# First edge pass of a graph network: the sum of both ends made by GpSimd instead of VectorE

**Profile.** One profiled execution on the slowest core, in us unless ns is written; L12 is line 12 of the kernel. 1 busy time (PEld: TensorE's weight loads), 2 busy tenths in 40 slices (PEclk: granted clock), 3 DMA queues, 4 the chain that ended last, 5 costly groups with the idle time before them and its releaser, 6 DMA issues. The chain is left out here.

```text
span 12288.6 us, 199456 instructions
## 1 busy us (share of the span) xinstructions
PE 8804.4 (72%) x51550; PEld 7108.9 (58%) x51550; DVE 8290.3 (67%) x20853; ACT 5972.8 (49%) x14810; POOL 6303.5 (51%) x5659
## 2 busy tenths in 40 slices
PE   2478888888888888817774444458888888888866
PEld 1256666666666666616663333346666666666656
DVE  3278887788787777767783333347777777777754
ACT  0167777777777777600000000026666666666642
POOL 0077777777777777718881000024554545444420
PEclk7589999999999999958885555569999999999988
DMA  1133333333333333425551000024444444444443
GB/s 34 49 95 105 105 105 104 104 105 107 104 105 105 104 104 104 104 92 173 174 171 38 16 18 12 18 61 143 146 145 143 146 143 146 144 144 143 146 123 107
DMA packets 1025152, 1301.80 MB, mean 106 GB/s; under 512 B 356442, under 2 KB 662016, under 8 KB 1024516
## 3 DMA queue, kind: packets, MB, share of 16 engines
q1 hardware_dynamic: 773636, 838.93, 21.5%
q0 software_dynamic: 251136, 459.61, 15.5%
HBM read 830.83 MB, written 467.10 MB: 106 GB/s over the span
## 5 line engine op out<-in xcount | busy, mean ns | idle before, releaser
L1461 POOL DMA_INDIRECT conv_src<-conv_table,conv_pair x1872 | 1821.9, 973 | 1833.1 <-DVE conv_prod L1621 1288.3
L1549 ACT ACTIVATE conv_scaled<-conv_onehot,conv_pair 128x128 f32<-128x128 f32 x5592 | 1659.2, 387 | 1267.5 <-DVE conv_onehot L1587 1211.4
L573 POOL DMA_INDIRECT att_dstg<-dst_table,att_rec x1680 | 1807.6, 1076 | 512.2 <-issue 511.0
L573 POOL DMA_INDIRECT att_srcg<-src_table,att_rec x1680 | 1757.4, 1046 | 529.5 <-issue 502.8
L632 PE MATMUL att_banks<-att_ident,att_ch 128*128 128x128 f32 (+1 forms) x5004 | 721.8, 282 | 756.3 <-ACT att_chT L721 756.3
L632 PEld LDWEIGHTS att_banks<-att_ident,att_ch 128*128 128x128 f32 (+1 forms) x5004 | 558.1, 139 | 966.4 <-ACT att_chT L721 855.2
L1491 PE MATMUL conv_banks<-conv_w_last,conv_hid 64*128 64x224 f32 x1858 | 631.2, 421 | 637.6 <-DVE conv_prod L1621 636.9
L1504 PE MATMUL conv_banks<-conv_prod,conv_onehot 128*128 128x192 f32 x3712 | 1073.4, 373 | 0.0
L1086 PE MATMUL attend_banks<-attend_wm,attend_onehot 128*128 128x168 f32 x4160 | 755.0, 351 | 393.1 <-POOL attend_wm L1067 213.0
L645 PE MATMUL att_banks<-att_w_b,att_chT 128*128 128x224 f32 x3328 | 1020.6, 389 | 0.0
L1631 DVE SCALAR_TENSOR_TENSOR conv_acc<-conv_acc,conv_keep,conv_banks 128x320 f32<-128x320 f32 x1856 | 894.3, 505 | 119.3 <-PE conv_banks L1513 118.5
(11 more groups left out here) (339 smaller groups left out, 22903.7 us busy)
## 6 DMA issues: line engine op xcount, KB each, us to landing
agg<-conv_acc SPq DMA_DIRECT2D x928, 288.0 KB, 2.8
attend_msg<-messages SPq DMA_DIRECT2D x520, 320.0 KB, 3.1
messages<-att_msg SPq DMA_DIRECT2D x416, 320.0 KB
conv_pair<-in_conv_rec SPq DMA_DIRECT2D x944, 70.0 KB, 2.0
att_es<-in_att_es SPq DMA_DIRECT2D x212, 256.0 KB
conv_src<-conv_table,conv_pair POOLq DMA_INDIRECT x1872
out_row<-agg SPq DMA_DIRECT2D x14, 2016.0 KB, 10.1
att_srcg<-src_table,att_rec POOLq DMA_INDIRECT x1680
```

Of the source, the lines that this page charges most:

```text
L573: g.indirect_dma_start(out=rows[slot][:, u, :], out_offset=None, in_=table[:, :], in_offset=bass.IndirectOffsetOnAxis(ap=rec[q][:, UNIT * ...
L1461: g.indirect_dma_start(out=src[q][:, u, 0, :], out_offset=None, in_=x_table[:, :], in_offset=bass.IndirectOffsetOnAxis(ap=ends[q][:, u // ...
L1549: last = s.activation(scaled[h][:, u, d, :], onehot[h][:, u, :], ACT.Copy, scale=geo[q][:, u // 2, u % 2, PLANE_AT[d]:PLANE_AT[d] + 1])
```

**Starting point.**

| what | value |
|---|---|
| median time of 3 runs | 12288.87 us (12284.63 to 12299.44) |
| the profiled execution: its own time, its span | 12290.52 us, 12288.6 us |
| granted TensorE clock, mean of the span | 0.848 |
| PE, PEld busy over the span | 8804.4 us (72%), 7108.9 us (58%) |
| DVE, ACT, POOL busy over the span | 8290.3 us (67%), 5972.8 us (49%), 6303.5 us (51%) |
| from 3500 to 5000 us, inside the pass: PE, PEld busy | 1246.90 us, 979.25 us |
| the same stretch: DVE, ACT, POOL busy | 1193.01 us, 1065.23 us, 1165.90 us |
| the same stretch: granted clock, DMA share | 0.95, 0.39 |

**Task.**

```python
# s, v: the normalised node rows
src_s = s @ msrc_ws;            src_v = einsum('nud,uk->nkd', v, msrc_wv)
dst_s = s @ mdst_ws + mdst_bs;  dst_v = einsum('nud,uk->nkd', v, mdst_wv)
ms = src_s[edge_src] + dst_s[edge_dst]          # the sum of both ends
mv = src_v[edge_src] + dst_v[edge_dst]
w1, w2, w3, w4, w5 = split(mlp(edge_scalars))   # weights of the edge
Y1 = SQ3 * rhat                                 # direction of the edge
ds = concat([w1 * ms, w4 * (einsum('eud,ed->eu', mv, Y1) / SQ3)])
dv = concat([(w2 * ms)[:, :, None] * Y1, w3 * mv, w5 * cross(mv, Y1) / SQ2])
ls, lv = linear(ds, dv)     # message of 160 features and logits of 8 heads per edge
```

**Change tried.** GpSimd makes the sum of both ends, one 128x160 instruction for each tile, in place of VectorE's one 128x640 instruction for each unit. In the loop the sum of tile u of the unit before stands behind the two gathers of tile u. The buffer `m` becomes two buffers in turn. Ahead of a unit's gathers GpSimd now also waits until the gathers of the unit before have all landed and until VectorE has finished the products of two units before that one. The sums of the first three units stand ahead of the loop. VectorE waits for `madd_done` in place of the gathers.

```diff
--- before.py
+++ after.py
@@ -458,7 +458,7 @@
         hid = [a.sb(f"hid{n}", [P, UNIT * P]) for n in range(2)]
         gsq = a.sb("gsq", [P, ITER, D])
         glen, glog = a.sb("glen", [P, ITER]), a.sb("glog", [P, ITER])
-        m = a.sb("m", [P, UNIT, FEAT])
+        m = [a.sb(f"m{h}", [P, UNIT, FEAT]) for h in range(2)]
         wS = a.sb("wS", [P, UNIT, WN])
         p0, p1, p2 = (a.sb(n, [P, UNIT, V, D]) for n in ("p0", "p1", "p2"))
         dot = a.sb("dot", [P, UNIT, V])
@@ -563,25 +563,42 @@
                 g.memset(rows3[:, :, :], 0.0)
                 g.memset(ones3[:, :], 1.0).then_inc(zeroed, 1)
 
-                def gather(k, slot, h, q, turn):
+                def sum_ends(u, slot, b):
+                    return g.tensor_tensor(m[b][:, u, :], srcg[slot][:, u, :], dstg[slot][:, u, :], ALU.add)
+
+                def gather(k, slot, h, q, turn, before=None):
 
                     hold(pool, pool_passed, (rec_landed[q], 16 * (turn + 1)))
-                    if not isinstance(k, int):
+                    if before is not None:
                         hold(pool, pool_passed, (madd_done, k - 3))
+                        hold(pool, pool_passed, (ends_landed[(slot - 1) % 4], 16 * 2 * UNIT * (before + 1)))
+                        hold(pool, pool_passed, (prod_done, k - 2))
                     for u in range(UNIT):
                         for rows, table, col in ((srcg, src_table, 0), (dstg, dst_table, 1)):
                             g.indirect_dma_start(out=rows[slot][:, u, :], out_offset=None, in_=table[:, :],
                                                  in_offset=bass.IndirectOffsetOnAxis(
                                                      ap=rec[q][:, UNIT * h + u, col:col + 1], axis=0))\
                                 .then_inc(ends_landed[slot], 16)
+                        if before is not None:
+                            last = sum_ends(u, (slot - 1) % 4, 1 - h)
+                    if before is not None:
+                        last.then_inc(madd_done, 1)
 
                 for k in range(4):
                     gather(k, k, k % 2, k // 2, 0)
+                for k in range(3):
+                    pool.wait_ge(ends_landed[k], 16 * 2 * UNIT)
+                    if k == 2:
+                        pool.wait_ge(prod_done, 1)
+                    for u in range(UNIT):
+                        last = sum_ends(u, k, k % 2)
+                    last.then_inc(madd_done, 1)
                 with pool.Fori(0, TURNS) as i:
                     for q in range(4):
                         it = 4 * i + q
                         for h in range(2):
-                            gather(2 * it + 4 + h, (2 * q + h) % 4, h, (q + 2) % 4, i + (q + 2) // 4)
+                            gather(2 * it + 4 + h, (2 * q + h) % 4, h, (q + 2) % 4, i + (q + 2) // 4,
+                                   2 * i + (2 * q + h + 3) // 4)
                 for slot in range(4):
                     pool.wait_ge(ends_landed[slot], 16 * 2 * UNIT * (ATT_ITERS // 2 + 1))
 
@@ -811,13 +828,11 @@
                     at_least(dve, h_done, 2 * g)
                     v.tensor_tensor(xn[:, :, :], xb[:, :, :], rs[:, :, :], ALU.mult).then_inc(xn_done, 1)
 
-                def endpoints(k, slot, turn, q, h):
-
-                    dve.wait_ge(ends_landed[slot], 16 * 2 * UNIT * (turn + 1))
+                def endpoints(k, q, h):
+
                     at_least(dve, prod_done, k)
-                    v.tensor_tensor(m[:, :, :], srcg[slot][:, :, :], dstg[slot][:, :, :], ALU.add).then_inc(madd_done, 1)
                     dve.wait_ge(madd_done, k + 1)
-                    mv = m[:, :, S:FEAT].rearrange("p u (c d) -> p u c d", d=D)
+                    mv = m[h][:, :, S:FEAT].rearrange("p u (c d) -> p u c d", d=D)
                     y = yx[q][:, UNIT * h:UNIT * h + UNIT, :]
                     v.tensor_tensor(p0[:, :, :, :], mv, bc(y[:, :, 0:3], 2, V), ALU.mult).then_inc(p_done, 1)
                     v.tensor_tensor(p1[:, :, :, :], mv, bc(y[:, :, 1:4], 2, V), ALU.mult)
@@ -838,9 +853,9 @@
                     dve.wait_ge(wev_done, 2 * k + 2)
                     v.tensor_tensor(ch[h][:, :, 0:C3].rearrange("p u (a c) -> p u a c", a=2),
                                     wS[:, :, 0:C3].rearrange("p u (a c) -> p u a c", a=2),
-                                    bc(m[:, :, 0:S], 2, 2), ALU.mult)
+                                    bc(m[h][:, :, 0:S], 2, 2), ALU.mult)
                     v.tensor_tensor(ch[h][:, :, C3:C4].rearrange("p u (c d) -> p u c d", d=D),
-                                    m[:, :, S:FEAT].rearrange("p u (c d) -> p u c d", d=D),
+                                    m[h][:, :, S:FEAT].rearrange("p u (c d) -> p u c d", d=D),
                                     bc(wS[:, :, 2 * S:2 * S + V], 3, D), ALU.mult)
                     v.tensor_tensor(ch[h][:, :, C4:C5], dot[:, :, :], wS[:, :, 2 * S + V:2 * S + 2 * V], ALU.mult)
                     dve.wait_ge(cross_done, k + 1)
@@ -877,23 +892,21 @@
                     normalise(g)
                     directions(g, g)
                 for k in range(2):
-                    endpoints(k, k, 0, 0, k)
+                    endpoints(k, 0, k)
                     products(k)
                     weigh(k, k)
                 with dve.Fori(0, TURNS) as i:
                     for q in range(4):
                         it, k = 4 * i + q, 8 * i + 2 * q
                         coming = (q + 1) % 4
-                        turns = [2 * i + (2 * q + 2 + h) // 4 for h in range(2)]
-                        slots = [(2 * q + 2 + h) % 4 for h in range(2)]
                         lengths(it + 2, (q + 2) % 4, i + (q + 2) // 4)
-                        endpoints(k + 2, slots[0], turns[0], coming, 0)
+                        endpoints(k + 2, coming, 0)
                         normalise(it + 2)
                         products(k + 2)
                         directions(it + 2, (q + 2) % 4)
                         finish(k, 0, it, q)
                         weigh(k + 2, 0)
-                        endpoints(k + 3, slots[1], turns[1], coming, 1)
+                        endpoints(k + 3, coming, 1)
                         products(k + 3)
                         weigh(k + 3, 1)
                         finish(k + 1, 1, it, q)
```

**After the run.** New time over old: 1.110, so slower.

The changed kernel takes 13647.2 us (13643.65 to 13666.48) against 12299.13 us (12284.63 to 12315.47): ratio 1.110, 95% interval 1.1088 to 1.1112, 1348 us slower.

The account below looks back on a forecast made before the run. GpSimd was taken as the limit of the edge pass; sums of 1.8 us and a landing wait of 1.1 us made 2.9 us a unit, about 1,200 us in 416 units, giving 13,480 us (12,950 to 14,000).

Parts of the forecast that it names:

- The limit: Edge pass: GpSimd never rests, 2995 of 3000 us in gathers and issue gaps; taking 0.83 us from VectorE frees no limit.
- The sums: Edge pass, GpSimd: one 128x160 sum takes about 0.45 us with a fixed part, four take 1.8 us a unit.
- The landing wait: Edge pass, GpSimd before a unit's gathers: landing 1.8 us behind the last gather, about 0.7 us covered, 1.1 us stay.
- The wait for VectorE's products: Edge pass, GpSimd: should not end last; VectorE needs 11.5 us, the new unit about 13.8 us, margin 2.3 us.
- The way to the other side: Edge pass: sums inside issue gaps, no landing wait, gathers 0.8 us back; unit 0.2 us shorter, about 12,205 us; 0.03 chance.

**Why the prediction was right.**

It said 13,480 us (12,950 to 14,000), slower; 13,647 us was measured.

**The limit: right.** It named GpSimd as the engine that never rests in the edge pass, 2995 of 3000 us in gathers and the gaps to issue them, so that work taken from VectorE is worth nothing and work put on GpSimd lengthens the pass. With VectorE's sum cut to 32 columns of one tile, and nothing put on GpSimd, the kernel took 12241 us against 12299 us, 0.5% less: nearly nothing, and that little came through GpSimd's gathers, 8.23 us a unit in place of 8.48 us.

**The main cause, stated outright:** GpSimd's time for a unit of four tiles rose from 10.92 to 14.37 us, by four sums (+2.13 us) and a wait for its own last gathers to land (2.02 us, which is 1.71 us beyond the usual issue gap of 0.30 us), less 0.27 us in the other gaps and 0.12 us of gathers. In 416 units that is 1435 us; the pass grew by 1438 us. Each part costs by itself: with only the wait put into the kernel before it took 13242 us (+943 us); with the sums on GpSimd and the wait moved behind two gathers, where it vanished, 13136 us (+838 us). The two add to 1781 us and not to 1348 us: in the changed kernel the last sum runs while the gathers land, which covers its 0.53 us, and with the wait moved GpSimd's gathers and sums, stretched by VectorE's work beside them, took 0.73 us a unit more than in the changed kernel.

**The sums: near.** The prediction took 0.45 us for one and 1.8 us for four, worked out from GpSimd's 1024- and 1536-element products and a fixed part that no row gave; they took 0.532 us and 2.13 us. It left the issue gaps as they were; the rows show 0.16 us in place of 0.30 us behind a sum, so the first three of a unit cost about 0.4 us each net. The Trainium skill, GPSIMD Engine Reference, section "3.1 Elementwise — side-by-side cycle accounting", puts a two-input f32 add of GpSimd at 4497 ns for 2048 elements, about 1.96 times VectorE's time. By that figure 160 elements would be an estimated 0.35 us, more with a fixed part; the trace has 0.532 us, and 2.13 us for four against VectorE's 0.83 us for the same sum, 2.6 times.

**The landing wait: the term that was mis-sized.** The prediction read 1.8 us from the start of VectorE's sum behind a last gather, took 0.7 us off for the last sum and an issue gap, and kept 1.1 us beyond the usual gap; 1.71 us were measured. The landing was not later than that: it came 1.60 us in the mean behind the end of the last gather. But GpSimd's next gather started 0.96 us behind the landing, 2.57 us behind that end. The prediction let the issue gap of 0.30 us run out during the wait; the runs show it, and more, behind the landing. With the wait alone put into the kernel before, VectorE waited for the same landing in 116 units and started 0.68 to 0.78 us ahead of GpSimd's gather, so a start read on VectorE is too early for GpSimd. What fills the time between landing and gather no run shows. The Trainium skill, DMA: Bandwidth & Descriptors, section "Anatomy of one DMA — SWDGE (gpsimd) path", gives a DMA from GpSimd a fixed cost of about 2.0 us and lays most of it to the receipt of the last write. The 1.60 us measured here are of that size, but counted from the end of the issuing instruction; no run here shows what they are made of.

**The wait for VectorE's products: right but for the start of the pass.** The prediction said that this second new wait of GpSimd would not end last, by a thin margin of 2.3 us. Between 2000 and 5000 us no wait of GpSimd ends with VectorE, and in a unit read from the timeline the products were done 3.9 us before the gather that stood behind both waits; 18.3 us ahead of the loop and 5.9 us at its first two units did end with them.

**The way to the other side: one part true.** It had the sums run inside the issue gaps and the gathers shrink by 0.8 us a unit. The gaps did give 0.27 us and the gathers 0.12 us, against 3.84 us of sums and waiting.

**What it left out:** the convolution, which the change does not touch, ran 88 us shorter (3640.1 to 3551.9 us), so the whole lost 1348 us where the pass lost 1438 us. That brought the forecast closer by luck: for the pass it had about 1,200 us, 2.9 us a unit, and 3.45 us were measured, 0.61 us of that miss in the wait and 0.33 us in the sums, less the 0.39 us that gaps and gathers gave back.

**What to carry to other kernels.**

Before work goes to another engine, add up busy time and issue gaps of the receiver in that very stage: GpSimd was busy for 51% of the span but full in this pass, because it spent 1.36 us on each gather that it issued. An engine that issues DMAs should not wait for its own last ones before it issues the next; here two gathers put ahead of the wait took 511 us off the changed kernel. The wait cost GpSimd 0.68 to 0.78 us more than the same landing seen from VectorE; read a wait on the engine that will take it.

**What the runs showed of the hardware.**

GpSimd and VectorE slow each other when they run side by side. In the changed kernel two of VectorE's 128x384 products, the second and the last of those that fill the channels `att_ch`, took 0.770 us and 0.682 us in the mean, against 0.550 and 0.549 us before. Groups of VectorE, 2000 to 5000 us, before and then after:

```profile
L842 DVE TENSOR_TENSOR att_ch<-att_m,att_wS 128x384 f32<-128x384 f32 x274 | 150.7, 550 | 0.0
L847 DVE TENSOR_TENSOR att_ch<-att_p,att_wS 128x384 f32<-128x384 f32 x274 | 150.4, 549 | 0.0
```

```profile
L857 DVE TENSOR_TENSOR att_ch<-att_m,att_wS 128x384 f32<-128x384 f32 x208 | 160.3, 770 | 0.0
...
L862 DVE TENSOR_TENSOR att_ch<-att_p,att_wS 128x384 f32<-128x384 f32 x208 | 141.9, 682 | 0.0
```

The means mix two cases. Timelines of the changed kernel, VectorE and then GpSimd:

```profile
3513.17 1.08 DVE L857 TENSOR_TENSOR att_ch<-att_m,att_wS 128x384 f32<-128x384 f32 x1
...
3520.41 0.55 DVE L857 TENSOR_TENSOR att_ch<-att_m,att_wS 128x384 f32<-128x384 f32 x1
```

```profile
3513.28 0.54 POOL L567 TENSOR_TENSOR att_m<-att_srcg,att_dstg 128x160 f32<-128x160 f32 x1
```

The 86 products of that line that met one of GpSimd's sums took 1.07 to 1.10 us, the other 122 took 0.54 to 0.58 us: they were longer by 0.53 us, as long as one sum, while the sum kept its 0.53 us.

The other way, GpSimd's sums took 0.605 us and not 0.532 us when the landing wait was moved away, and those that met no instruction of VectorE kept 0.532 us there too. The Trainium skill, GPSIMD Engine Reference, section "1. Specifications", says that GpSimd shares its SBUF interfaces with VectorE and contends with VectorE instructions with two SBUF inputs; these rows of products and sums fit that, on both engines. GpSimd's gathers are stretched too: in all five kernels those that met no instruction of VectorE took 0.95 to 0.98 us, and with the landing wait moved one beside VectorE's 128x1024 product took 1.75 us.

The untouched convolution was about 90 us shorter in both kernels in which GpSimd made the sums (3551.9 and, with the wait moved, 3551.3 us) and not in those in which VectorE made them (3640.1 before, 3640.7 with the wait alone, 3645.2 us with the small sum). VectorE's waits there, before (8196 to 11850 us) and then after (9633 to 13198 us):

```profile
DVE conv_prod L1611 <- issue: 121.0, 77, 4.9
```

```profile
DVE conv_prod L1624 <- issue: 8.0, 6, 1.6
```

VectorE's gaps that nothing in the profile explains, at the first product of a pair, fell from 121.0 to 8.0 us. What makes them, and why they follow a change in an earlier phase, was not tried and stays open.
